# Two attention heads of the last token tile move from gathered rows to the dense table product, in eight added steps per batch row

### Which function is being tuned?

```python
def _pk(x, Wq_pk, pk_keys):                      # P = 2, HEADS = 8, 64 keys a side
    q = (x @ Wq_pk).reshape(b, n, P, HEADS, DIM_KEY).transpose(2, 0, 1, 3, 4)
    sim = jnp.einsum('pbnhd,pkhd->pbnhk', q, pk_keys)
    scores, idx = jax.lax.top_k(sim, 16)
    index = (idx[0][..., :, None] + 64 * idx[1][..., None, :]).reshape(b, n, HEADS, 256)
    score = (scores[0][..., :, None] + scores[1][..., None, :]).reshape(b, n, HEADS, 256)
    final_scores, pk_idx = jax.lax.top_k(score, 16)
    final_indices = jnp.take_along_axis(index, pk_idx, axis=-1)
    return jax.nn.softmax(final_scores, axis=-1), final_indices
...
q = (x @ Wq).reshape(b, n, HEADS, DIM) * DIM ** (-0.5)
kv_scores, indices = _pk(x, Wq_pk, pk_keys)
ind = indices + offsets                          # head h has rows h*4096 .. of the tables
k = jnp.einsum('bnhk,bnhkd->bnhd', kv_scores, keys_table[ind])
v = jnp.einsum('bnhk,bnhkd->bnhd', kv_scores, values_table[ind])
attn = softmax(causal(q @ k^T));  out = (attn @ v) @ Wo
```

### Which lines change?

Heads 2 and 3 of the last tile (tokens 250 to 374), the "corner", no longer go through the gathers. The last tile gathers for two heads only, four tokens to a gather, so that it needs 32 gathers in place of 63: 158 per batch row. The corner gets eight steps of its own behind the 64 (`STEPS` is 72). Each covers 2 x 256 table rows of two heads for 125 tokens: exponent products 500 wide, four rank products 250 wide, one exponential and one weight operation on 1000 elements, and eight table products of 125 columns, each with a table piece of 512 KB of its own (24 pieces per row, not 16). In the exponent step two products for different columns of one PSUM bank open it, with the start flag at the first alone. The last tile's search finds the places of six heads in place of four, and the rows of two. The sims, parts, eats and front slices are set at other steps, the gathers are paced over the 72 steps, and `miss4` shares memory with `away`. The key codes are loaded in place of computed. A cut of the diff; left out are sizes, renamed semaphores and index arithmetic of the same kind:

```diff
-PAIR_ROWS = (TT + 1) // 2
 GROUP = 16
 RING = 3
-NG = -(-PAIR_ROWS // GROUP)
-GROUPS = [range(g * GROUP, min((g + 1) * GROUP, PAIR_ROWS)) for g in range(NG)]
 GH = 4
 DH = H - GH
+CH = 2
+ALLD = DH + CH
+LASTC = NT - 1
+GATHER_HEADS = [GH] * LASTC + [GH - CH]
+TOKENS = [HK // (n * K) for n in GATHER_HEADS]
+APART = [(TT - 1) // n for n in TOKENS]
+PAIR_ROWS = APART[0] + 1
+UNITS = [(c, range(t, min(t + GROUP, APART[c] + 1))) for c in range(NT) for t in range(0, APART[c] + 1, GROUP)]
+NU = len(UNITS)
+PLACES = [u % RING for u in range(NU - 1)] + [1]
+REUSED = [next(d for d in range(1, NU) if PLACES[(u - d) % NU] == PLACES[u]) for u in range(NU)]
+EATEN = [sum(c <= last for c, _ in UNITS) for last in range(NT)]
+GATHERS = sum(len(ts) for _, ts in UNITS)
+ROWS_BEFORE = [sum(len(ts) for k, ts in UNITS if k < c) for c in range(NT)]
 CHUNKS = NK * NK // 128
 HALF = CHUNKS // 2
-STEPS = DH * HALF
+CORNER = DH * HALF
+STEPS = CORNER + HALF // 2
 PIECE = 8
 SLOTS = 4
-PACE, FIRST_PACED = 3, 48
+PIECES = 4 * DH + HALF // 2
+PIECE_USED = [4 * (i + 1) if i < 4 * DH else CORNER + (i - 4 * DH + 1) for i in range(PIECES)]
+PARTS = 2 * DH + 2
+FIRST_PACED = 54
...
+def slices(c):
+
+    gone = ("miss_0", "fold_0", "miss_1", "fold_1") if c < LASTC else ("away_1", "near_1")
+    return [(name, cost) for name, cost in SLICES if name not in gone]
+
+
+SHARE = 3.0
 ITEMS = [(h, c) for h in (7, 0, 1, 2, 3, 4, 5, 6) for c in range(NT)]
 OLD = 5 * NT
-SIM_AT = [2 + m * 7 // 3 for m in range(len(ITEMS))]
+SIM_AT = [2 + m * 8 // 3 for m in range(len(ITEMS))]
 TURN_AT = [at + 4 for at in SIM_AT]
-QUERY_AT = {4: 12, 6: 24, 0: 46, 2: 48}
+QUERY_AT = {4: 12, 6: 24, 0: 50, 2: 52}
 VALUE_AT = {h: SIM_AT[3 * k] + 1 for k, h in enumerate((7, 0, 1, 2, 3, 4, 5, 6))}
-EAT_AT = [u * 56 // (NT * NG) for u in range(NT * NG)]
+EAT_AT = [0, 5, 10, 14, 20, 27, 34, 41, 49, 57]
 FLIP_AFTER = 2
 AHEAD = 4
-PART_AT = {1: 3, 2: 19, 3: 35, 0: 48}
+PART_AT = {1: 3, 2: 19, 3: 35, 4: 48, 0: 54}
...
+        def piece_of(parts, i):
+
+            return parts[:, i // 2 % 2, i % 2, :] if i < 2 * DH else parts_corner[:, i % 2, :]
...
-                for i in range(4 * DH):
+                for i in range(PIECES):
                     if i == 11 and kind != "first":
                         store(n)
-                    if not (kind == "last" and i + SLOTS >= 4 * DH):
-                        sp.wait_ge(s_main, n * STEPS + 4 * (i + 1))
-                        piece((i + SLOTS) % (4 * DH))
-
-            sp.dma_start(kdup[64:68], minus.rearrange("r h (j k) -> r h j k", j=2)).then_inc(s_kdup, 16)
+                    if not (kind == "last" and i + SLOTS >= PIECES):
+                        sp.wait_ge(s_main, n * STEPS + PIECE_USED[i])
+                        piece((i + SLOTS) % PIECES)
...
+                i = 0
+                for u, (c, ts) in enumerate(UNITS):
+                    if ts[0] == 0:
+                        pool.wait_ge(s_fT, n * NT + (c + 1))
+                    pool.wait_ge(s_rf, n * NU + (u + 1 + RING - REUSED[u]))
+                    settle(pool)
+                    for j, t in enumerate(ts):
+                        at, event = divmod(i * (3 * STEPS) // GATHERS, 3)
+                        if paced and event == 0:
+                            pool.wait_ge(s_w, n * STEPS + (FIRST_PACED - STEPS + at))
+                            settle(pool)
+                        if paced and event == 1:
+                            pool.wait_ge(s_D, n * STEPS + (FIRST_PACED - STEPS + at + 1))
+                            settle(pool)
+                        if paced and event == 2:
+                            pool.wait_ge(s_X, n * STEPS + (FIRST_PACED - STEPS + at + 2))
+                            settle(pool)
+                        nc.gpsimd.indirect_dma_start(
+                            out=rows[:, PLACES[u] * GROUP + j, :], out_offset=None, in_=table[:, :],
+                            in_offset=bass.IndirectOffsetOnAxis(ap=idxT[:, c, t:t + 1], axis=0),
+                        ).then_inc(s_g[PLACES[u]], 16)
+                        i += 1
...
+                    if p >= CORNER:
+                        for i in range(CH):
+                            if r == 0:
+                                both = ps[:, j, 0:2 * CH * TT].rearrange("p (f h t) -> p f h t", f=2, h=CH)[:, :, i, :]
+                                mm(both, kdup[:, i].rearrange("p j k -> p (j k)"),
+                                   u[:, LASTC * TT:T].unsqueeze(1).broadcast_to([D + ALLD, 2, TT]), start=(i == 0), stop=True, open_bank=True)
+                        last = mm(ps[:, j, 0:2 * CH * TT], moves[:, r, j, :], parts_corner[:].rearrange("p f t -> p (f t)"),
+                                  start=False, stop=True, open_bank=True)
+                        continue
                     if r == 0 and half == 1:
                         mm(ps[:, j, 0:T], drop[:, j, :], parts[:, h % 2, 0, :], start=False, stop=True, open_bank=True)
                     if r == 0 and half == 0:
-                        mm(ps[:, j, 0:T], kdup[:, h].rearrange("p j k -> p (j k)"), u[:, :], start=True, stop=True, open_bank=True)
+                        mm(ps[:, j, 0:T], kdup[:, CH + h].rearrange("p j k -> p (j k)"), u[:, :], start=True, stop=True, open_bank=True)
                     last = mm(ps[:, j, 0:T], moves[:, r, j, :], parts[:, h % 2, half, :], start=False, stop=True, open_bank=True)
                 last.then_inc(s_X, 1)
...
+                if h < DH:
+                    last = mm(ps[:, 5 + half, 0:T], kpart[:, CH + h, half].rearrange("p a k -> p (a k)"), u[:, :])
+                else:
+                    for k in range(CH):
+                        last = mm(ps[:, 5 + half, k * TT:(k + 1) * TT], kpart[:, k, half].rearrange("p a k -> p (a k)"), u[:, LASTC * TT:T])
+                last.then_inc(s_pt, 1)
...
                 rank = rank_front if p < AHEAD else rank_dense
                 for j in range(2):
-                    last = mm(ps[:, 2 + j, 0:T], pick[:, (p % HALF) * 2 + j, :], rank[:, p // HALF, :])
+                    if p < CORNER:
+                        last = mm(ps[:, 2 + j, 0:T], pick[:, (p % HALF) * 2 + j, :], rank[:, p // HALF * T:(p // HALF + 1) * T])
+                    else:
+                        for half in range(2):
+                            last = mm(ps[:, 2 + j, half * CH * TT:(half + 1) * CH * TT], pick[:, half * HALF + (p - CORNER) * 2 + j, :], rank[:, DH * T:])
                 last.then_inc(s_D, 1)
...
             def product(n, p):
-                if p % 4 == 0:
-                    pe.wait_ge(s_piece[p // 4 % SLOTS], n * (16 * DH) + 16 * (p // 4 // SLOTS + 1))
+                piece = p // 4 if p < CORNER else 4 * DH + p - CORNER
+                if p % 4 == 0 or p >= CORNER:
+                    pe.wait_ge(s_piece[piece % SLOTS], n * (16 * PIECES // SLOTS) + 16 * (piece // SLOTS + 1))
                 pe.wait_ge(s_w, n * STEPS + (p + 1))
                 if p % HALF == 0:
-                    pe.wait_ge(s_acc, n * DH + (p // HALF + 1))
+                    pe.wait_ge(s_acc, n * (DH + 1) + (p // HALF + 1))
+                if p >= CORNER:
+                    for at in range(8):
+                        j, half, i = at // 4, at // 2 % 2, at % 2
+                        col = (half * CH + i) * TT
+                        last = mm(ps[:, 4, i * TT:(i + 1) * TT], dtab[:, piece % SLOTS, at * 128:(at + 1) * 128], w[:, p % 2, j, col:col + TT],
+                                  start=(p == CORNER and at == 0), stop=(p == STEPS - 1 and at == 7), open_bank=True)
+                    last.then_inc(s_main, 1)
+                    return
                 for j in range(2):
                     at = (p % 4) * 2 + j
-                    last = mm(ps[:, 4, 0:T], dtab[:, (p // 4) % SLOTS, at * 128:(at + 1) * 128], w[:, p % 2, j, :],
+                    last = mm(ps[:, 4, 0:T], dtab[:, (p // 4) % SLOTS, at * 128:(at + 1) * 128], w[:, p % 2, j, 0:T],
                               start=(p % HALF == 0 and j == 0), stop=(p % HALF == HALF - 1 and j == 1))
                 last.then_inc(s_main, 1)
...
+                wide = T if p < CORNER else 2 * CH * TT
+                nc.scalar.activation(ex[:, p % 2, :, 0:wide], ps[:, 0:2, 0:wide], ACT.Exp).then_inc(s_ex, 1)
...
             def dense_head(h, n):
                 act.wait_ge(s_main, n * STEPS + HALF * (h + 1) if h >= 0 else n * STEPS)
-                nc.scalar.copy(kvT[:, GH + h % DH, :], ps[:, 4, 0:T]).then_inc(s_acc, 1)
+                if h >= 0:
+                    nc.scalar.copy(kvT[:, GH + h, :], ps[:, 4, 0:T]).then_inc(s_acc, 1)
+                else:
+                    nc.scalar.copy(kvT[:, GH - CH:GH, LASTC * TT:T], ps[:, 4, 0:CH * TT].rearrange("p (h t) -> p h t", h=CH)).then_inc(s_acc, 1)
...
                         if name[:5] == "away_":
                             h = 2 * int(name[5])
                             if h > 0:
                                 linked()
+                            else:
```

(97 more changed lines are left out.)

200 lines of the change are left out of this document (99 added, 101 removed).

### What did one profiled run look like?

How to read it: one execution, slowest core, us unless ns; L and a number is a source line. 1 busy time by engine, 2 the same in 40 slices (tenths; PEclk the granted TensorE clock), 3 DMA queues, 4 the chain that set the end, 5 groups by cost and what they waited for, 6 DMA issues and landing times.

```text
span 5046.6 us, 100237 instructions
## 1 busy us (share of the span) xinstructions
PE 4033.5 (80%) x26721; PEld 2594.2 (51%) x26721; DVE 3933.6 (78%) x16438; ACT 2268.7 (45%) x5431; POOL 3121.0 (62%) x3410
## 2 busy tenths in 40 slices
PE   5677777147889888888888888888888897978887
PEld 4455554024555555555555555555555555555565
DVE  4677776889787888887978887878888887979732
ACT  3333334124545454544454544444445454545443
POOL 0011110257777777777777777777777777777772
PEclk8899999579999999999999999999999999999998
DMA  1000000223323333323333323233333333333331
GB/s 48 1 0 0 0 0 13 55 58 83 91 81 91 82 90 85 91 81 91 82 91 85 92 80 92 81 92 84 88 85 92 83 89 86 86 87 88 87 91 31
DMA packets 157928, 354.76 MB, mean 70 GB/s; under 512 B 71717, under 2 KB 75813, under 8 KB 156969
## 3 DMA queue, kind: packets, MB, share of 16 engines
q0 software_dynamic: 96912, 200.34, 15.6%
q1 hardware_dynamic: 60440, 148.01, 9.5%
HBM read 345.49 MB, written 4.61 MB: 69 GB/s over the span
## 4 chain that ended last, share of the span: by engine, by line
DVE 39%; PE 19%; issue 14%; POOL 5%; ACT 2%; DMA 2%; DVEq 1%; POOLq 0%; ACTq 0%
PE ps L958 19%; DVE w L1565 5%; DVE topi L1382 5%; POOL rows L946 5%; DVE top L1376 4%; DVE miss L1507 3%; DVE sc L1388 3%; DVE away L1536 2%; DVE miss L1512 2%; DMA rows<-table_dram,idxT 2%; DVE idxf L1541 2%; DVE sm L1575 2%; DVE cs L1388 2%; DVE fin L1376 1%; DVE left L1346 1%
## 5 line engine op out<-in xcount | busy, mean ns | idle before, releaser
L946 POOL DMA_INDIRECT rows<-table_dram,idxT x3024 | 3033.7, 1003 | 1020.2 <-issue 797.3
L958 PE MATMUL ps<-w,dtab 128*128 128x375 f32 x4096 | 1522.8, 495 | 0.0
L1565 DVE SCALAR_TENSOR_TENSOR w<-ps,ex 128x750 f32<-128x750 f32 x1024 | 955.2, 933 | 654.9 <-PE ps L958 592.4
L958 PEld LDWEIGHTS ps<-w,dtab 128*128 128x128 f32 x4096 | 781.4, 198 | 357.0 <-issue 50.9
L1234 ACT ACTIVATE ex<-ps 128x750 f32<-128x750 f32 x1024 | 817.0, 798 | 307.6 <-PE ps L958 291.9
L958 PE MATMUL ps<-rank_dense,half 128*128 128x375 bf16 x1920 | 471.1, 327 | 295.9 <-DVE w L1565 293.4
L958 PE MATMUL ps<-parts,half 128*128 128x375 bf16 x2176 | 551.8, 336 | 69.7 <-ACT ex L1234 44.6
L476 POOL COPY states<-n_h 64x32 f32 (+1 forms) x375 | 76.2, 203 | 750.5 <-DVE n_h L465 750.5
L958 PEld LDWEIGHTS ps<-rank_dense,half 128*128 128x128 bf16 x1920 | 150.8, 97 | 750.8 <-DVE w L1565 576.9
L367 PE MATMUL ps<-which,bias 128*64 128x256 bf16 (+2 forms) x3123 | 397.5, 280 | 8.7 <-DVE which L446 8.7
L958 PE MATMUL ps<-rows,wmat 128*32 128x128 f32 x6048 | 231.9, 297 | 184.2 <-DMA rows<-table_dram,idxT 182.8
(11 more groups left out here) (216 smaller groups left out, 6456.8 us busy)
## 6 DMA issues: line engine op xcount, KB each, us to landing
dtab<-dense_dram SPq DMA_DIRECT2D x256, 512.0 KB
rows<-table_dram,idxT POOLq DMA_INDIRECT x3024
xin<-x_dram SPq DMA_DIRECT2D x16, 187.5 KB
half<-halves_dram POOLq DMA_DIRECT2D x1, 1920.0 KB, 13.0
early<-early_dram SPq DMA_DIRECT2D x1, 1800.5 KB, 9.1
rows_in<-hh SPq DMA_DIRECT2D x16, 93.8 KB, 2.2
rows_in<-uu SPq DMA_DIRECT2D x16, 93.8 KB, 2.2
u_front<-rows_in SPq DMA_DIRECT2D x16, 93.8 KB
```

Of the source, the lines that this page charges most:

```text
L946: nc.gpsimd.indirect_dma_start(out=rows[:, place * GROUP + j, :], out_offset=None, in_=table[:, :], in_offset=bass.IndirectOffsetOnAxis(ap ...
L958: return nc.tensor.matmul(out_, lhsT, rhs, start=start, stop=stop, skip_group_check=open_bank)
L1565: nc.vector.scalar_tensor_tensor(w[:, p % 2, :, :], ps[:, 2:4, 0:T], float(K), ex[:, p % 2, :, :], ALU.is_lt, ALU.mult).then_inc(s_w, 1)
```

### What were the times without the change?

| | before |
|---|---|
| median of 3 runs | 5046.38 us (5044.98 to 5047.61) |
| profiled execution, its own time | 5048.65 us |
| its span | 5046.6 us |
| granted TensorE clock, mean | 0.936 of full speed |
| TensorE matmul busy | 4033.5 us, 80% |
| VectorE busy | 3933.6 us, 78% |
| ScalarE busy | 2268.7 us, 45% |
| GpSimd busy | 3121.0 us, 62% |
| gathers (line 946) | 3024, mean 1003 ns |
| chain that ended last | DVE 39%, PE 19%, issue 14%, POOL 5% |

### What was expected?

GpSimd's gather stream was taken as the bound. Per batch row 183 us of search steps, 36 of light steps and 24 of corner steps make 243 against 248, 80 us less over 16 rows: 4970 us, range 4850 to 5110.

### What happened to the run time?

The edit cost 2.9% of the run time.

The changed kernel takes 5191.81 us (median of 8 runs, 5185.71 to 5196.55) against 5045.68 us (8 runs, 5039.22 to 5049.32): ratio 1.029, 95% interval 1.0279 to 1.0302, 146 us slower.

A forecast was written before the change was run, and what follows sets the result against it.

The forecast's parts named there:

- GpSimd bounds the kernel before, and leaves the path: Gather stage: 189 gathers of 1.31 us fill the 248 us row; with 158 GpSimd needs 207 us and stops bounding.
- What leaving the path gives: The 64 old steps of a row: 183 us for 50 with search plus 36 for 14 light ones, against 248 before.
- 14 light ones at 2.6: Lightly loaded steps of a row: estimated 2.6 us each, 2.86 less their waits for gathers, 36 us together.
- The 18 steps in 68 us: Stretch after 2500 us: 3.8 us per step with VectorE only 56% busy, read as light steps partly waiting for gathers.
- A limit near the bound: TensorE and VectorE stand close behind GpSimd; TensorE, 86% busy, rises to some 235 of 243 us, capping further gain.
- Eight steps at 3.0 us, 24 per row: Added corner steps: TensorE's exponent, rank and table products take 3.0 us in each, 24 us per row.
- About 12 us more on VectorE per row: VectorE's added work: eight weights of 1.23 us and a little more search, about 12 us net per row.
- The way to the other side: Strongest case for slower (0.31): TensorE's idle time stays, 24 us come on top; row 255 us, kernel 5150 us.

### Why was the prediction wrong?

The outcome: 5191.81 us against 5045.68, 2.9% slower, where 4970 us was forecast, in a range up to 5110.

**The main cause.** Eight added steps and a wider search cost more than the gathers had held up. With only the gathers reduced from 189 to 158 per batch row, and nothing added, the kernel took 4856.95 us: the gathers' whole worth is 187 us, 11.7 us per row, 10.3 in the middle rows. What the corner adds (eight steps of table product for two heads of the last tile, and the search of their places), over that kernel, is 335 us, 21 us per row. The one less the other is the loss of 146 us, to within 2. In the middle rows the account closes (lengths of rows from the starts of the weight operations):

```
us per middle row
kernel before                                      247.75
gathers 189 -> 158, nothing else                   237.45   -10.30
+ corner and search, search placed as before       264.58   +27.13  (corner steps 24.4, the 64 others +2.7)
+ work spread over the 72 steps = changed kernel   258.15    -6.43
```

**GpSimd bounds the kernel before, and leaves the path: right.** It issued gathers with 0.3 us between them and hardly waited, and fewer gathers alone made the kernel faster; in the changed kernel it waits 466 us of 2000 for TensorE and VectorE, and no wait of TensorE's for a gather is left.

**What leaving the path gives: wrong, the step that failed.** The prediction let the 64 old steps fall from 248 to 219 us per row once GpSimd left the path: 183 us for 50 steps with search, 3.66 each, and 36 for 14 light ones at 2.6, the wait for gathers taken out of them. They fell to 231.4. The light steps never waited for gathers: the 13 steps without search (0 to 6 and 58 to 63) took 37.8 us in the kernel before, 2.9 each, and 38.1 with the gathers reduced and nothing else changed. The 18 steps in 68 us from which the wait was read off had one stall ahead of them: the window begins in step 52, whose next weight comes 8.6 us later. That stall, with two smaller ones in steps 44 and 48, was nearly all that the gathers held up; the rest ran at the pace of TensorE and VectorE already. In the changed kernel the first ten steps, before the search begins, take 3.07 us on the mean (the row's change lies there, 4.4 and 4.3 us for the first two), and the 54 others, not 50, carry search, at 3.72 us: 30.7 + 200.7. The size of the relief could be read from the waits of the kernel before: 94.1 us of TensorE waiting for gathers in 2000 us, 11.7 us per row, where the middle rows gained 10.3. (That the whole kernel gained 11.7 per row too is chance: its last row alone gained 41.9.)

**A limit near the bound.** That TensorE and VectorE stood close behind was said, but then used as a cap only. Before the change they were 85% and 84% busy, and much of their idle time was a wait for each other: with the gathers reduced and none of TensorE's waits for them left, TensorE still waited 182.7 us of 2000 for VectorE's weights and VectorE 176.5 for TensorE. The added work filled little of it: TensorE went to 88%, not to the 97% (235 of 243 us) that the sum let it reach.

The Trainium skill, Perfetto Trace Analysis, section "Identifying the Most-Contended Engine", takes the engine of highest occupancy as the one to work on first, and holds TensorE's matmul busy time a bad measure of how close it is to its limit. By that rule, with 77% for GpSimd and 84% for VectorE in 2000 to 4000 us, GpSimd does not come first. The outcome agrees in its direction: relieving GpSimd gave little, and work put on the two others was paid. Yet GpSimd was the bound, its 0.3 us of issue ahead of each gather being outside its busy time, and taking a sixth of its gathers away did make the kernel 3.7% faster by itself. One of the two measures that the section takes for TensorE in place of matmul busy time, the share of weight loads, went from 53% to 58% and would not have warned either.

**Eight steps at 3.0 us, 24 per row: right in size, in part by luck.** With search, sims and queries placed as before they took 24.4 us. But a step in which nothing else stood took 2.63 us, bound by TensorE: 0.42 for the two exponent products and 0.43 for the four rank products, priced at 0.68 each, and 1.78 for the table products, priced at 1.76 (the terms add up to 3.12, not 3.0). The exponent and rank products were priced by their busy time, of which a part overlaps the next product's. Eight such steps are 21 us; the first and the last hold other work and the row's change, 4.4 and 5.0 us. In the changed kernel, with search and attention work moved into them, the eight take 26.7.

**About 12 us more on VectorE per row: right as busy time (191 us in all, 12.0 per row), but taken as hidden for the most part.** Without the search of two heads in the last tile the changed kernel took 5121.76 us, 70 us less, all in the three steps where that search lies, because VectorE bounds them. The work saved on the row numbers of two heads (one pair of operations, 3.6 us per row) may offset part of it, as the 64 old steps grew by 2.7 us only with the old steps of the search; no run takes that pair by itself.

**The way to the other side** named in the prediction (TensorE's idle time is latency and stays, the added 24 us come on top of what the freed gathers give back, a row of 255 us, 5150 us) is nearly what happened: 258.2 us and 5192.

**Not the cause.** The new steps of search, sims and queries: with the old ones the kernel took 5288.77 us, 97 more. The transfers of the table pieces, 24 per row in place of 16: TensorE's waits in the changed kernel show none for a DMA between 2000 and 4000 us (such waits, 27.6 us of 2000, stand only in a kernel whose corner steps were made nearly empty, with the old placement). The start flag given once for a bank: the Trainium skill, PSUM — Partial Sum Buffer, section "The four PSUM rules", has it as one of two ways to keep two accumulation groups open in a bank; it replaces no instruction, and no run here times it alone.

**Open.** With the corner's products, exponential and weights cut to 8 columns the kernel took 5058.63 us, 133 less, but the eight steps still took 19.7 us per row. How much of that is the turn of the loop itself, how much the row's change and the search placed there, was not taken apart. With so little work TensorE's granted clock fell to 0.52 in those steps, where it was 1.00 in the changed kernel, so that the 133 us are probably too low for the columns. Of the 335 us that the corner adds, the columns (133) and the search of two heads (70) make 203, if they add; some 130 are not divided. A nearly empty step took 0.49 us where nothing waited, so eight bare turns are by estimate 3.9 us per row, 63 us of these 130.

### What carries over to other kernels?

An engine without idle time is the bound, but what its relief is worth is the time that the others wait for it: sum the waits of the next engines for its results (here 94 of 2000 us, 11.7 per row, of which the middle rows gained 10.3) and price the gain by that, not by the engine's own saved time (31 gathers of 1.31 us, 41 us per row). When work is moved off it to engines at 85%, count on paying most of its cost there: here it added 27.1 us to a row, 20.7 once the search was spread anew, and bought 10.3. Before counting light stretches as slack, look where in them the time goes: one stall of some us looks like a slow stretch in an average.

### What did the runs show of the hardware?

At each batch row's change, where the program's loop starts over, TensorE sits idle without a releaser, and is then clocked low. TensorE's timeline of the changed kernel there:

```profile
2349.06 1.94 PE L990 MATMUL ps<-w,dtab 128*128 128x125 f32 x16
2350.84 0.48 PE L990 MATMUL ps<-rank_front,half 128*128 128x375 bf16 x2
2353.83 0.81 PE L990 MATMUL ps<-parts,half 128*128 128x375 bf16 x2 [2.51 <-issue]
2354.43 3.25 PE L990 MATMUL ps<-w,dtab 128*128 128x125 f32 x16
```

The granted clock was 1.00 in 2345 to 2351 us and 0.54 in 2354 to 2357.4, and the same 16 passes took 3.25 us in place of 1.94. The idle time is there eight times in 2000 us, once per row, 18.3 us in all; the kernel before has it too, 15.6 us in eight. Why it is there, no run shows. Taking work out of the corner did not shorten it: with narrow corner steps the last step before it grew from 4.9 to 6.5 us, and the granted clock of the whole kernel fell from 0.959 to 0.928.
